# A graph network's opening stage, its closing batch norm and its untaken branches, rewritten

### What does this kernel compute?

```python
h = jnp.maximum(_layernorm(x, axis=-1), 0.0)
# layer 0
Wh = h @ W.T
norms = jnp.linalg.norm(Wh, axis=1, keepdims=True)
sim = Wh @ Wh.T / (norms * norms.T + EPS)
mask = (adj > 0) | jnp.eye(N, dtype=bool)
alpha = jax.nn.softmax(jnp.where(mask, sim, -jnp.inf), axis=1)
x = x + alpha @ Wh
...
# layer 3, after its attention
mean, var = jnp.mean(h_prime, axis=0), jnp.var(h_prime, axis=0)
h_prime = gamma * (h_prime - mean) * jax.lax.rsqrt(var + EPS) + beta
x = x + jax.nn.relu(h_prime)
```

### Which lines change?

The first two blocks become one (`open_front`). x comes in three pieces and a tail, the adjacency rows have a place each and are all requested at once, and the product with W follows the layer norm pair by pair of tiles; two of the eleven row tiles of the adjacency are converted there. The conversions of the other nine (ACT, which also sums each row for the neighbour count), all eleven turnings (PE) and copies to `g.AT` (DVE) move into `cosine_long`, between its cosines, exponentials and masks, at places given by three tables. The matmuls that counted neighbours go. `batchnorm_out` turns its input so that features lie on the partitions, takes mean and variance by one statistics instruction per chunk, applies scale, shift and relu in one ACT instruction, and turns the result back; six stores take the place of eleven. The matmul programs of `cosine_short` and `gat_rowwise` become loops on PE.

```diff
+ROWS_EARLY = 2
+X_PIECES = [(0, 4), (4, 8), (8, NT - 1)]
...
+def open_front(nc, g, x_dram, adj_dram, wT, wT_dram, adj, wh, nsq):
...
+            for i, (lo, hi) in enumerate(X_PIECES):
+                sp.dma_start(g.x[:, lo:hi, :],
+                             x_dram[lo * 128:hi * 128, :].rearrange("(t p) f -> p t f", p=128)).then_inc(x_in[i], 16)
             sp.wait_ge(cleared, 1)
+            sp.dma_start(g.x[0:TAIL, NT - 1, :], x_dram[(NT - 1) * 128:N, :]).then_inc(x_in[-1], 16)
+            for t in range(NT):
+                k = adjacency_rows(t)
+                sp.dma_start(adj.slot[t][0:k, :], adj_dram[t * 128:t * 128 + k, :]).then_inc(adj.arrived[t], 16)
 
...
+            def turn(n):
+                a, k = ln.pairs[n]
+                if n >= 3:
+                    pe.wait_ge(ln.out, n - 2)
+                pe.wait_ge(ln.h_ok, a + k)
+                for q in range(k):
+                    for f in range(2):
+                        mm = pe.transpose(ln.tp[n % 3][:, f, q * 128:(q + 1) * 128],
+                                          ln.h[:, a + q, f * 128:(f + 1) * 128], g.ident[:, :])
+                mm.then_inc(ln.turned, 1)
+
+            def product(t):
+                pe.wait_ge(ln.out, t // 2 + 1)
+                if t >= 3:
+                    pe.wait_ge(wh_out, t - 2)
+                for k in range(2):
+                    mm = pe.matmul(bank[t % 3][:, 0:D], g.hT[:, k, t * 128:(t + 1) * 128], wT[:, k, :],
+                                   start=k == 0, stop=k == 1)
+                mm.then_inc(wh_mm, 1)
+
+            turn(0)
+            pe.wait_ge(w_in, 16)
+            for n in range(1, len(ln.pairs)):
+                turn(n)
+                product(2 * n - 2)
+                product(2 * n - 1)
+            product(NT - 1)
+            pe.wait_ge(least_ok, 1)
+            pe.transpose(small[0:1, 0:128], least[:, :], g.ident[:, :])
+            pe.transpose(small[0:1, 128:256], nsq[:, NT - 1:NT], g.ident[:, :]).then_inc(least_mm, 1)
...
+            act.dma_start(wT[:, :, :], wT_dram).then_inc(w_in, 16)
+            act.wait_ge(ln.v, 1)
+            act.activation(warm[:, :], ln.eps[:, 0:1], ACT.Sqrt).then_inc(warmed, 1)
+            act.wait_ge(ln.measured, 2 * NT)
+            act.activation(ln.std[:, :], g.mv[:, :, 1], ACT.Sqrt, bias=ln.eps[:, 0:1]).then_inc(ln.std_ok, 1)
+            act.wait_ge(ln.scale_ok, 1)
+            for t in range(NT):
+                act.activation(ln.h[:, t, :], g.x[:, t, :], ACT.Relu, bias=ln.shift[:, t:t + 1],
+                               scale=ln.rstd[:, t:t + 1]).then_inc(ln.h_ok, 1)
+            act.wait_ge(cleared, 8)
+            for t in range(ROWS_EARLY):
+                convert_rows(act, g, adj, t)
+            for t in range(NT):
+                act.wait_ge(wh_out, t + 1)
+                if t >= 2:
+                    act.wait_ge(nsq_ok, t - 1)
+                act.activation(squares[:, t % 2, :], wh[:, t, 0:D], ACT.Square,
+                               accum_out=nsq[:, t:t + 1]).then_inc(nsq_ok, 1)
+
+        @block.vector
+        def _(dve):
+            c = Chain(dve, ln.v)
+            c.done(dve.memset(ln.eps[:, :], 1e-5))
+            for t in range(NT):
+                piece = next((i for i, (lo, hi) in enumerate(X_PIECES) if lo <= t < hi), len(X_PIECES))
+                if t == NT - 1:
+                    dve.wait_ge(cleared, 1)
+                measure(dve, g, t, x_in[piece], 16, ln.measured)
+            dve.wait_ge(ln.measured, 2 * NT)
+            dve.wait_ge(ln.std_ok, 1)
+            c.step(dve.reciprocal(ln.rstd[:, :], ln.std[:, :]))
+            dve.scalar_tensor_tensor(out=ln.shift[:, :], in0=g.mv[:, :, 0], scalar=-1.0, in1=ln.rstd[:, :],
+                                     op0=ALU.mult, op1=ALU.mult).then_inc(ln.scale_ok, 1)
+
+            def keep(n):
+                a, k = ln.pairs[n]
+                dve.wait_ge(ln.turned, n + 1)
+                dve.tensor_copy(g.hT[:, :, a * 128:(a + k) * 128], ln.tp[n % 3][:, :, 0:k * 128]).then_inc(ln.out, 1)
+
+            def copy(t):
+                dve.wait_ge(wh_mm, t + 1)
+                dve.tensor_copy(wh[:, t, 0:D], bank[t % 3][:, 0:D]).then_inc(wh_out, 1)
+
+            keep(0)
+            for n in range(1, len(ln.pairs)):
+                keep(n)
+                copy(2 * n - 2)
+                copy(2 * n - 1)
+            copy(NT - 1)
+            dve.wait_ge(nsq_ok, NT)
+            dve.tensor_reduce(least[:, :], nsq[:, 0:NT - 1], axis=AX.X, op=ALU.min).then_inc(least_ok, 1)
+
+            dve.wait_ge(least_mm, 1)
+            dve.tensor_reduce(least1[:, :], small[0:1, 0:128 + TAIL], axis=AX.X, op=ALU.min).then_inc(least_ok, 1)
+            dve.wait_ge(least_ok, 2)
+            dve.tensor_scalar(g.near[:, :], least1[:, :], 1.0, None, ALU.is_ge).then_inc(least_ok, 1)
+
+
+def convert_rows(act, g, adj, t):
+
+    k = adjacency_rows(t)
+    act.wait_ge(adj.arrived[t], 16)
+    act.activation(g.A[0:k, t, 0:N], adj.slot[t][0:k, :], ACT.Copy,
+                   accum_out=adj.degree[0:k, t:t + 1]).then_inc(adj.rows_ok, 1)
+
+
+def turn_rows(pe, g, adj, banks, r):
+
+    pe.wait_ge(adj.rows_ok, r + 1)
+    if r >= 2:
+        pe.wait_ge(adj.kept, r - 1)
+    for c in range(NT):
+        wide, narrow = banks[r % 2]
+        out = wide[:, c * 128:(c + 1) * 128] if c < 8 else narrow[:, (c - 8) * 128:(c - 7) * 128]
+        mm = pe.transpose(out, g.A[:, r, c * 128:(c + 1) * 128], g.ident16[:, :])
+    mm.then_inc(adj.turned, 1)
+
+
+def keep_rows(dve, g, adj, banks, r):
+
+    wide, narrow = banks[r % 2]
+    dve.wait_ge(adj.turned, r + 1)
+    dve.tensor_copy(g.AT[:, 0:8, r * 128:(r + 1) * 128],
+                    wide[:, :].rearrange("p (c i) -> p c i", i=128)).then_inc(adj.kept_wide, 1)
+    dve.tensor_copy(g.AT[:, 8:NT, r * 128:(r + 1) * 128],
+                    narrow[:, 0:(NT - 8) * 128].rearrange("p (c i) -> p c i", i=128)).then_inc(adj.kept, 1)
+
+
+def fewest_neighbours(dve, g, adj, out):
+
+    dve.wait_ge(adj.rows_ok, NT)
+    dve.tensor_reduce(adj.fewest[:, :], adj.degree[:, :], axis=AX.X, op=ALU.min).then_inc(out, 1)
+
+
...
-def cosine_attention(nc, g, wT):
+def cosine_attention(nc, g, d):
...
+        early = so.sb("early", [128, 4 * N], F32)
+        space = so.sb("space", [128, NT * NP], F32)
+        spare = [space[:, NT * a:NT * (a + w)].bitcast(I32) for a, w in CH]
+        pt = [space[:, NT * a:NT * (a + w)].rearrange("p (t i) -> p t i", i=w) for a, w in CH]
+        adj.slot = [early[:, t * N:(t + 1) * N].bitcast(I32) if t < 4 else spare[t // 4][:, (t % 4) * N:(t % 4 + 1) * N] for t in range(NT)]
+        adj.arrived = [so.sem(f"arrived{t}") for t in range(NT)]
...
+        open_front(nc, g, d["x"], d["adj"], wT, by_partition(d["L0_WT"]), adj, wh, nsq)
         long = nc.values_load(g.near[0:1, 0:1], min_val=0, max_val=1)
         with nc.If(long == 1):
+            cosine_long(nc, g, adj, wh, nsq, pt)
         with nc.Else():
+            rest_of_graph(nc, g, adj)
...
+
+        banks = [(ag[2 * i][:, :].bitcast(F16), ag[2 * i + 1][:, :].bitcast(F16)) for i in range(2)]
+        turns = {(0, 7): 0, (0, 8): 1, (0, 9): 2, (0, 10): 3, (1, 3): 4, (1, 4): 5, (1, 5): 6, (1, 6): 7,
+                 (1, 7): 8, (1, 8): 9, (1, 9): 10}
+        converts = {(0, 0): 2, (0, 2): 3, (0, 4): 4, (0, 6): 5, (0, 8): 6, (0, 10): 7, (1, 0): 8, (1, 2): 9, (1, 4): 10}
+        keeps = {(0, 3): 4, (0, 5): 5, (0, 7): 6, (0, 9): 7, (0, 10): 8, (1, 0): 9, (1, 1): 10}
...
@@ -401,6 +475,8 @@
                             mm = pe.matmul(cosb[n % 4][:, 0:w], uT[p][:, k, t * 128:(t + 1) * 128],
                                            uT[r][:, k, a:a + w], start=q == 0 and k == 0, stop=q == 2 and k == 1)
                     mm.then_inc(cos_mm, 1)
+                    if (c, t) in turns:
+                        turn_rows(pe, g, adj, banks, turns[c, t])
 
             def add_up(c):
                 for r in range(CH[c][0] // 128, (CH[c][0] + CH[c][1]) // 128):
@@ -415,9 +491,13 @@
 
             cosines(0)
             cosines(1)
+            pe.wait_ge(adj.kept, NT)
             add_up(0)
             cosines(2)
             add_up(1)
+            pe.wait_ge(few_ok, 1)
+            pe.wait_ge(exp_ok, 3 * NT)
+            pe.transpose(cosb[0][0:1, 0:128], adj.fewest[:, :], g.ident[:, :]).then_inc(few_mm, 1)
             add_up(2)
 
         @block.scalar
...
@@ -432,13 +512,21 @@
                 for t in range(NT):
                     n = NT * c + t
                     act.wait_ge(cos_mm, n + 1)
+                    if t == 0:
+                        act.wait_ge(adj.rows_ok, (ROWS_EARLY, 8, NT)[c])
                     act.activation(pt[c][:, t, :], cosb[n % 4][:, 0:w], ACT.Exp).then_inc(exp_ok, 1)
+                    if (c, t) in converts:
+                        convert_rows(act, g, adj, converts[c, t])
 
         @block.vector
         def _(dve):
-            for t in range(NT):
```

(261 more changed lines are left out.)

104 lines of the change are left out of this document (25 added, 79 removed).

### Where does the old version spend its time?

The page is one execution under the profiler, slowest core; times in us unless marked ns, Lnnn a source line. Parts: engine busy times, 40 slices in busy tenths (PEclk is TensorE's granted clock), DMA queues, the critical chain, the costliest instruction groups (busy, mean ns, idle before and its releaser), DMA issues. The chain is left out here.

```text
span 1277.9 us, 19449 instructions
## 1 busy us (share of the span) xinstructions
PE 1060.7 (83%) x7557; PEld 821.7 (64%) x7557; DVE 741.5 (58%) x1206; ACT 395.5 (31%) x684; POOL 220.4 (17%) x162
## 2 busy tenths in 40 slices
PE   3699977799998588978899999999999964388863
PEld 3578852688887357736647768585776743278862
DVE  4452346999995636085315645354564533699946
ACT  4341124223232620052113323232332312445511
POOL 1000000355451000040000000000000020168832
PEclk9889988799999598979799999999999986789997
DMA  7000010000000000010200000000000000000001
GB/s 260 23 1 1 1 35 0 1 2 0 0 1 1 26 1 1 2 39 21 91 1 1 1 0 0 0 0 0 0 0 1 1 6 13 1 2 0 0 12 44
DMA packets 14102, 18.70 MB, mean 15 GB/s; under 512 B 3561, under 2 KB 11904, under 8 KB 14026
## 3 DMA queue, kind: packets, MB, share of 16 engines
q1 hardware_dynamic: 13754, 17.46, 4.1%
q10 hardware_dynamic: 272, 0.26, 0.1%
HBM read 16.33 MB, written 1.39 MB: 14 GB/s over the span
## 5 line engine op out<-in xcount | busy, mean ns | idle before, releaser
L1051 DVE SCALAR_TENSOR_TENSOR gat8h_neg<-gat8h_row,gat_hj,g_AT 128x512 f16<-128x512 f32 (+1 forms) x264 | 163.2, 697 | 12.7 <-ACT gat8h_parts L1031 7.2
L952 PE MATMUL gat8h_ag<-gat8h_vv,gat8h_neg 128*128 128x260 f16 x968 | 169.5, 276 | 0.0
L954 PE MATMUL gat8h_ag<-gat8h_vv,g_AT 128*128 128x130 f16 x968 | 168.0, 221 | 0.0
L1798 PE MATMUL steps_sums<-g_AT,ggnns_nm 128*128 128x512 f16 (+1 forms) x660 | 129.0, 354 | 7.6 <-DVE ggnns_nm L2023 4.8
L1825 PE MATMUL steps_gate<-steps_uv,ggnns_gw 128*128 128x512 f32 (+1 forms) x540 | 125.5, 372 | 0.0
L1259 DVE SCALAR_TENSOR_TENSOR gat3h_neg<-gat3h_row,gat_hj,g_AT 128x1354 f16<-128x1354 f32 x72 | 111.2, 1619 | 7.9 <-ACT gat3h_copied L1220 7.6
L1135 PE MATMUL gat3h_ag<-gat3h_vv,gat3h_neg 128*128 128x132 f16 x968 | 95.4, 225 | 16.5 <-POOL gat3h_neg L1180 8.9
L1798 PEld LDWEIGHTS steps_sums<-g_AT,ggnns_nm 128*128 128x128 f16 x660 | 63.3, 98 | 70.7 <-DVE ggnns_nm L2023 5.9
L1541 POOL TENSOR_TENSOR g_x<-g_x,l_mb 128x256 f32<-128x256 f32 x22 | 22.8, 1067 | 496.0 <-issue 421.3
L952 PEld LDWEIGHTS gat8h_ag<-gat8h_vv,gat8h_neg 128*128 128x128 f16 x968 | 94.7, 98 | 19.7 <-issue 3.0
L1825 PEld LDWEIGHTS steps_gate<-steps_uv,ggnns_gw 128*128 128x128 f32 x540 | 95.8, 189 | 16.0
(11 more groups left out here) (331 smaller groups left out, 1715.9 us busy)
## 6 DMA issues: line engine op xcount, KB each, us to landing
load_stage<-in_adj_dram SPq DMA_DIRECT2D x10, 677.0 KB, 10.7
g_x<-in_x_dram SPq DMA_DIRECT2D x1, 1280.0 KB
out_dram<-g_x SPq DMA_DIRECT2D x10, 128.0 KB
l_mw<-in_L_lin_dram SPq DMA_DIRECT2D x2, 512.0 KB, 4.1
gates_wst<-in_r_WT_dram SPq DMA_DIRECT2D x1, 768.0 KB
gates_wst<-in_z_WT_dram SPq DMA_DIRECT2D x1, 768.0 KB
gates_wst<-in_h_WT_dram SPq DMA_DIRECT2D x1, 768.0 KB
l_aw<-in_L_W_dram SPq DMA_DIRECT2D x1, 512.0 KB, 3.8
```

What stands on the lines that cost most here:

```text
L952: pe.matmul(out, neg[e % MB][c][:, t, off:off + 128], vv[e][:, t, 0:4, :], start=t == 0, stop=False)
L954: mm = pe.matmul(out[:, 2 * V1:4 * V1], g.AT[:, t, (a + i) * 128:(a + i + 1) * 128], vv[e][:, t, 4:6, :], start=False, stop=t == NT - 1)
L1051: dve.scalar_tensor_tensor(out=neg[e % MB][c][:, t, :], in0=row[c][:, :, :].rearrange("p q i -> p (q i)")[:, 0:wd], scalar=hj[:, t, bass.d ...
L1798: mm = pe.matmul(sums[number[("sum", c, m)] % 2][:, 0:w], nm[p][:, t, f * 128:(f + 1) * 128], adj[:, t, a:a + w], start=t + p == 0, stop=t ...
```

### What were the times without the change?

| | us |
|---|---|
| median of 3 executions | 1283.01 (1279.11 to 1283.9) |
| the profiled execution | 1279.7 |
| its span | 1277.9 |
| PE busy in the span | 1060.7 (83%) |
| DVE busy | 741.5 (58%) |
| ACT busy | 395.5 (31%) |
| POOL busy | 220.4 (17%) |
| PE busy from 40 to 80 us | 29.2 of 40 |
| PE busy from 1240 to 1278 us | 11.6 of 38 |

### Faster or slower?

New time over old: 0.9763, so faster.

The changed kernel takes 1252.45 us (median of 4 executions, 1244.42 to 1254.47) beside 1282.12 us for the kernel before (4 executions). The ratio is 0.9763, 95% interval 0.9729 to 0.9797: faster by 29.7 us. The profiled execution took 1251.63 us, with a span of 1249.8 us.

The account below looks back on a forecast made before the run. The prediction took the front and the final batch norm to be chains of short steps with TensorE partly idle, so savings there shorten the time: 1283 - 19 - 12 = 1252 us, 8 times in 10 between 1240 and 1264.

Parts of the forecast that it names:

- 19 us off the front: Stretch up to the first cosine matmul: 29 us gained there, less turning moved between the cosines and a hold; net 19.
- The flag falls near 32 us: Front, before the cosines: rows begin near 13, transposes take 5, norms and flag 3; flag near 32 us instead of 60.3.
- The cosines start near 42.5 us: End of the front: flag to cosines about 10.5 us instead of 11.7, so cosines start near 42.5, a gain of 29.
- The turning costs 9.0 us between the cosines and holds the sums up for 1.5: Cosine phase: 121 transposes (9.0 us) move between matmuls, TensorE the limit; last turned rows delay the sums some 1.5 us.
- The batch norm gains 12 us: End of the span: last scaling step to end 17.4 to about 12 us, steps before it 9.7 to about 3.
- The rival: Cosine phase: nine conversions and turning run serially, TensorE at lower clock some 28 us more; near 1292 us; slower 0.03.
- The loops change nothing: General paths, in branches these inputs do not take: the loops were counted as nothing.

### Why was the prediction right?

The forecast was 1252 us: 19 us off the front and 12 us off the batch norm, and nothing for the loops. The first measurement was 1252.45 us, 29.7 us less; the second, in a later set of runs, 1245.82 us, 36.8 us less than the kernel before had there. The main cause is what was forecast: the front no longer keeps the first layer's product behind the adjacency, which brings the second layer 22 to 24 us earlier in the two profiles of the whole change, and the batch norm takes 21.6 us instead of 34.9. Alone, the front took 17.5 us off the median and the batch norm 16.1; together that is 33.6, and the intervals of both ratios lie below 1 (0.9788 to 0.9924 and 0.9798 to 0.9933). What each step within the front is worth, apart from the others, was not run.

- **The flag falls near 32 us.** It fell at 29.85. The normalised rows began at 12.46 us (13 forecast), and the product followed pair by pair. Of the 4.0 us by which these rows came earlier, 2.7 are the statistics of x, which now comes in pieces: they ended at 11.55 instead of 14.24. Another part is the square-root table, loaded at 1.28 us while x was still on its way; before, its 1.28 us stood on the path at 14.3. The Trainium skill, page "ScalarE: Activation LUTs", section "Rules for kernel authors", says to budget about 2.7 us for a switch to another set of tables; in the kernel before the load took 1.28 us and the square root began right behind it, at 15.62, so the trace shows half of that budget, and the trace decides.
- **The cosines start near 42.5 us.** They started at 40.33, a gain of 31.6 us where 29 was forecast.
- **The turning costs 9.0 us between the cosines and holds the sums up for 1.5, with TensorE the limit.** TensorE was the limit (39.87 of 39.90 us busy), but the cost was 7.7 us in all: the transposes of a tile overlap the matmuls around them, so a tile with its turning takes 2.08 us (the distance of two starts of a tile's matmuls) and not the sum of the two busy times (0.79 and 1.63 us). The hold did not show: the first sum starts at 80.24 us, within the last cosine tile's matmuls (78.76 to 80.40).
- **The batch norm gains 12 us.** It gained 13.3: 8.2 from its start to the scaling step (17.5 to 9.3 us) and 5.1 from there to the end (17.4 to 12.3 us), where 6.7 and 5.4 were forecast.
- **The rival: conversions and turning fall serially into the cosines, and gaps keep TensorE at its lower clock there.** They did not: TensorE had no gap there (39.87 of 39.90 us busy), and the granted clock of that stretch was 0.95 of 2.4 GHz, where it was 0.93 before the change.
- **The loops change nothing.** With them alone the kernel took 0.9993 of the time, 0.9964 to 1.0023. That is with the old front; in the one profile of the new front without them the step out of the first layer's branch took 3.2 us longer than with them (DVE waited 5.11 us instead of 1.90), so there they may count.

What was forecast too small was the gain of the touched parts, 37.7 us in the first profile against 31: the front gave 24.4 (22.3 in the second profile) where 19 were forecast, because the cosines began 2.2 us earlier than thought, turning and hold cost 2.8 us less, and the sums behind them took 0.5 us less. That the first time agreed to half a microsecond is partly luck, since 9.6 us went again in the untouched stretch. That loss is not the change's: the same code ran the stretch 8.3 us faster the second time, and a kernel with the new batch norm alone, which changes nothing ahead of its last steps, had 6.5 us of it. It lies mostly in the last attention, which took 107.7 us at a granted clock of 0.98 and 114.5 us at 0.91. There TensorE waits for masks in seven gaps between heads, and after some of them its clock is 1.2 GHz for part of the next head: after six of the seven in the profile at 0.91, after one of the seven in the second profile of the same code, at 0.98. The Trainium skill, page "TensorE: Matmul & The Clock Gate", section "HAM oscillation — how this bites in real kernels", tells of a loop whose groups of matmuls are parted by waits for DMAs, so that the clock falls and the next group begins cold, in every pass; the first profile comes near that, with 28 matmul records in 2 us at the lower clock and 48 at the higher, the second does not. The waits add up to about the same in both, 13.7 us in 8 pieces of up to 2.4 us in the first and 13.1 us in 12 pieces of up to 1.9 us in the second; whether that split makes the clock fall or comes of it stays open, and so does what decides between them in an execution.

At equal mean clock the change shows with less spread, though roughly only, as the mean also depends on which stretches a kernel holds. Executions of the kernel before with a mean clock of 0.912 took 1279.6 to 1279.9 us, and those of the whole change 1244.4 to 1245.5: 35 us.

### What carries over to other kernels?

Price each touched stretch between two marks of the timeline, and then look at the untouched stretch in between: if it moved too, compare its granted clock over several profiles before anything is blamed on the change. Work that only waits for a bulk load (here conversions and transposes) can go beside matmuls that do not need it yet, and costs no more than its own time on the engine that is busy there: 7.7 us here, for transposes that were 9.0 us of TensorE's work before. When a reduction over partitions forces several passes, turning the data once, so that the statistics and the scaling run along the free dimension, can be cheaper than the passes: 21.6 us instead of 34.9 here.

### What did the runs show of the hardware that was not expected?

The same instructions of one attention took 107.7 to 114.6 us in six profiles, with the granted clock from 0.98 down to 0.91, as it fell after one to six of the seven gaps between heads; over whole executions of the kernel before, times ran from 1274.08 us at a mean clock of 0.914 to 1292.32 at 0.897, about half of what the change is worth. And the step out of the taken branch of the first layer, past the code of the one not taken, held DVE for 1.40 us in all three profiles with the old front, with loops in the general paths or without; with the new front it held DVE for 1.90 us in both profiles with loops, and for 5.11 us in the one with that code unrolled. Why it was so long there stays open.
